# Decay scores of a linear-attention mixer: the six low levels computed as 32-wide diagonal blocks

**Profiler page.** The page is one execution under the profiler, slowest core; times in us unless marked ns, Lnnn a source line. Parts: engine busy times, 40 slices in busy tenths (PEclk is TensorE's granted clock), DMA queues, the critical chain, the costliest instruction groups (busy, mean ns, idle before and its releaser), DMA issues.

```text
span 1916.0 us, 29823 instructions
## 1 busy us (share of the span) xinstructions
PE 1823.9 (95%) x11604; PEld 1361.1 (71%) x11604; DVE 1022.4 (53%) x2155; ACT 744.5 (39%) x1542; POOL 659.2 (34%) x831
## 2 busy tenths in 40 slices
PE   4886899999999999999999999999999999999888
PEld 2575746986489845997479855997479864898457
DVE  5675365635565365645655365644656365653531
ACT  5842345133542346133452245223451335322441
POOL 2242333423353233523343232632343232532110
PEclk9897999999999999999999999999999999999789
DMA  4001000000000000000000000000000000000000
GB/s 151 11 23 45 12 2 11 1 1 23 12 1 1 12 12 12 1 1 23 12 1 1 11 13 12 1 1 22 12 1 1 1 23 1 1 1 11 1 1 11
DMA packets 20202, 23.78 MB, mean 12 GB/s; under 512 B 960, under 2 KB 18784, under 8 KB 20064
## 3 DMA queue, kind: packets, MB, share of 16 engines
q1 hardware_dynamic: 19728, 20.83, 3.4%
q0 software_dynamic: 336, 1.05, 0.2%
HBM read 17.68 MB, written 4.19 MB: 11 GB/s over the span
## 4 chain that ended last, share of the span: by engine, by line
PE 84%; DVE 4%; ACT 2%; issue 2%; POOL 1%; POOLq 0%; DVEq 0%; ACTq 0%
PE ring L1457 17%; PE ring L1442 17%; PE ring L1497 8%; PE ring L1418 7%; PE ring L1428 6%; PE ring L1594 5%; PE attn_out L1614 4%; PE ring L1552 3%; PE ring L1574 3%; PE ring L1577 2%; PE ring L1410 2%; PE ring L1597 2%; PE ring L1466 2%; PE ring L1528 1%; PE ring L1530 1%
## 5 line engine op out<-in xcount | busy, mean ns | idle before, releaser
L1203 DVE TENSOR_REDUCE maxes<-ring 128x2 f32<-128x768 f32 (+7 forms) x292 | 198.0, 735 | 91.8 <-PE ring L1577 90.9
L1127 DVE COPY_PREDICATED scores_t<-masks,ring 128x512 f32<-128x512 uint16 x224 | 160.7, 731 | 104.2 <-issue 95.3
L670 POOL TENSOR_TENSOR rstd<-mean_var,eps_and_power 128x2 f32<-128x2 f32 x96 | 19.3, 201 | 493.1 <-DVE mean_var L1050 493.1
L1497 PEld LDWEIGHTS ring<-big 128*128 128x128 f32 x1536 | 180.4, 194 | 10.8 <-issue 4.9
L1497 PE MATMUL ring<-big 128*128 128x128 f32 x1536 | 182.7, 277 | 4.4 <-POOL big L721 3.1
L721 POOL TENSOR_TENSOR big<-big,decay_blocks 128x256 f32<-128x256 f32 x192 | 141.0, 747 | 111.3 <-issue 86.5
L1457 PE MATMUL ring<-w_down,big 128*128 128x256 f32 x768 | 172.4, 380 | 0.0
L1457 PEld LDWEIGHTS ring<-w_down,big 128*128 128x128 f32 x768 | 144.5, 190 | 18.5
L693 POOL TENSOR_TENSOR mix<-mix,z_t 128x512 f32<-128x512 f32 x80 | 86.2, 1104 | 152.4 <-DVE mix L1097 152.4
L1594 PE MATMUL ring<-big 32*128 32x512 f32 (+3 forms) x1024 | 123.9, 481 | 3.4 <-issue 1.7
L894 ACT ACTIVATE big<-ring,up_bias 128x256 f32<-128x256 f32 x192 | 80.5, 470 | 99.0 <-PE ring L1442 99.0
(11 more groups left out here) (192 smaller groups left out, 3483.2 us busy)
## 6 DMA issues: line engine op xcount, KB each, us to landing
x_in<-in_x SPq DMA_DIRECT2D x8, 512.0 KB, 3.8
out<-x_z_xb SPq DMA_DIRECT2D x8, 512.0 KB, 2.9
delta<-in_x SPq DMA_DIRECT2D x7, 512.0 KB, 3.8
w_mlp<-in_wm SPq DMA_DIRECT2D x2, 1024.0 KB, 7.0
w_mlp<-in_w_exp_t SPq DMA_DIRECT2D x1, 1028.0 KB, 14.1
v_ones<-in_w_con SPq DMA_DIRECT2D x1, 1024.0 KB, 9.9
w_k<-in_wk SPq DMA_DIRECT2D x1, 512.0 KB, 7.4
rope<-in_rope POOLq DMA_DIRECT2D x1, 512.0 KB, 6.6
```

The costliest lines, as they stand in the source:

```text
L1127: ins = nc.vector.copy_predicated(scores[:, h, :, :], lmask[:, lv, :].bitcast(U16).unsqueeze(1) .to_broadcast([P, NT, P]), chunks)
L1203: nc.vector.tensor_reduce(maxes[:, t % 2, qt, 32 * gs[0] + row:32 * gs[-1] + row + 1:32], banks[:, first:last, lo:hi], AX_X, ALU.max).then ...
L1497: ins = mm(ps[:, tok], kg[:, h, tok], q[:, h, tok], start=True, stop=True)
```

**Starting point.**

| what | value |
|---|---|
| time of the profiled execution | 1917.86 us |
| its span | 1916.0 us |
| mean granted TensorE clock | 0.976 of full |
| TensorE matmul busy | 1823.9 us (95%) |
| VectorE, ScalarE, GpSimd busy | 1022.4, 744.5, 659.2 us |
| full 128x128 products of levels 0 to 5 (L1497) | 182.7 us busy, 1536 instructions |
| products of level 6, 32 columns by 32 (L1494) | 10.4 us busy, 512 instructions |
| predicated copies of the scores (L1127) | 160.7 us busy, 224 |
| key products on GpSimd (L721), of levels 2 and up | 141.0 us busy, 192 |
| chain of waits that ended last | TensorE 84%, VectorE 4%, ScalarE 2%, GpSimd 1% |

**Computes.**

```python
def step(h, xs):
    qi, ki, vi, wi = xs
    kv = ki[..., :, None] * vi[..., None, :]
    oi = jnp.einsum('bhk,bhkv->bhv', qi, h + u[None, :, :, None] * kv)
    h = h * jnp.exp(wi)[..., None] + kv
    return (h, oi)
...
x = x + attn_a(layernorm(x), ...)   # the mixer above, H = 4 heads
x = x + ffn(layernorm(x), ...)
x = x + attn_b(layernorm(x), ...)
x = x + ffn(layernorm(x), ...)
```

**Patch.** In levels 0 to 5 only the four 32x32 blocks on the diagonal of a chunk are multiplied (24x24 at s = 8, 16x16 at s = 16), each with 32, 24 or 16 key columns as weights and as many query columns streamed, written to PSUM partitions 0, 32, 64 or 96 by its place. Two heads share a bank: 32 short products fill 256 columns. The predicated copy takes 256 columns of two heads at once into a new tile `score_blocks`. Scores cleared once at the start receive these blocks in one step `place` between level 5 and level 6, four ScalarE copies of 32 partitions by 512. In level 6 the predicated copy through a mask becomes two plain copies of 32 partitions for a head. The products of queries and keys with the decay are the same instructions; steps of levels 0 to 5 are now two a level instead of four.

```diff
+SUB = 32
+SMALL = 6
+PAIRS = H // 2
...
-        return [("A", lv, h) for h in range(H)]
+        return [("A", lv, i) for i in range(PAIRS if lv < SMALL else H)]
...
-    o += level(5) + dn("M", 0, 0, 1) + level(6) + dn("M", 0, 2, 3) + [("norm", "G", 0)]
+    o += level(5) + dn("M", 0, 0, 1) + [("place",)] + level(6) + dn("M", 0, 2, 3) + [("norm", "G", 0)]
...
+def heads(lv, i):
+    return (2 * i, 2 * i + 1) if lv < SMALL else (i,)
...
+        blocks = sb("score_blocks", [P, H * NT, SUB])
...
-            def scaled_k(lv, h):
+            def scaled_k(lv, i):
                 s = LEVELS[lv]
-                if h == 0 and lv >= 2:
+                if i == 0 and lv >= 2:
                     pool.wait_ge(*after(tree_ready, lv - 1))
-                pool.wait_ge(*bank_full(("A", lv, h)))
-                if lv > 1:
-                    pool.wait_ge(*after(kg_level, (lv - 2) * H + h + 1))
-                kv = kg[:, h, :].rearrange("p (m two s) -> p m two s", two=2, s=s)[:, :, 0, :]
-                dv = dblk[lv - 1][:, h, :].rearrange("p (m two) -> p m two", two=2)[:, :, 1]
-                nc.gpsimd.tensor_tensor(kv, kv, dv.unsqueeze(2).to_broadcast([P, T // (2 * s), s]),
-                                        ALU.mult).then_inc(*one(kg_level))
+                pool.wait_ge(*bank_full(("A", lv, i)))
+                for h in heads(lv, i):
+                    if lv > 1:
+                        pool.wait_ge(*after(kg_level, (lv - 2) * H + h + 1))
+                    kv = kg[:, h, :].rearrange("p (m two s) -> p m two s", two=2, s=s)[:, :, 0, :]
+                    dv = dblk[lv - 1][:, h, :].rearrange("p (m two) -> p m two", two=2)[:, :, 1]
+                    nc.gpsimd.tensor_tensor(kv, kv, dv.unsqueeze(2).to_broadcast([P, T // (2 * s), s]),
+                                            ALU.mult).then_inc(*one(kg_level))
...
+            def blocks_placed():
+                act.wait_ge(*after(a_copied, PAIRS * SMALL))
+                if b == 0:
+                    act.wait_ge(consts.h, N_CONSTS)
+                for a in range(0, P, SUB):
+                    ins = nc.scalar.activation(scores[a:a + SUB, :, :, a:a + SUB].rearrange("p h c k -> p (h c) k"),
+                                               blocks[a:a + SUB, :, :], ACT.Copy)
+                ins.then_inc(*one(placed))
...
-            def level(lv, h):
+            def level(lv, i):
 
                 s = LEVELS[lv]
-                key = ("A", lv, h)
-                if b == 0 and lv == 0 and h == 0:
+                key = ("A", lv, i)
+                if b == 0 and lv == 0 and i == 0:
                     dve.wait_ge(*loaded(masks_in))
                     dve.wait_ge(consts.h, N_CONSTS)
                 if lv == 1:
-                    dve.wait_ge(*after(dec_ready, h + 1))
-                if lv >= 2 and h == 0:
+                    dve.wait_ge(*after(dec_ready, heads(lv, i)[-1] + 1))
+                if lv >= 2 and i == 0:
                     dve.wait_ge(*after(tree_ready, lv - 1))
                 dve.wait_ge(*bank_full(key))
-                if lv >= 1:
-                    dve.wait_ge(*after(a_copied, (lv - 1) * H + h + 1))
-
-                chunks = bank(key)[:, :].rearrange("p (c n) -> p c n", c=NT)
-                if s == P // 2:
-                    ins = nc.vector.tensor_copy(scores[0:s, h, :, s:P], chunks[0:s, :, s:P])
+                if 1 <= lv < SMALL:
+                    dve.wait_ge(*after(a_copied, copied_number(lv - 1, i)))
+
+                if lv < SMALL:
+                    n = PAIRS * NT
+                    ins = nc.vector.copy_predicated(blocks[:, i * n:(i + 1) * n, :], lmask[:, lv, :].bitcast(U16).unsqueeze(1)
+                                                    .to_broadcast([P, n, SUB]),
+                                                    bank(key)[:, 0:n * SUB].rearrange("p (n k) -> p n k", k=SUB))
                 else:
-                    ins = nc.vector.copy_predicated(scores[:, h, :, :], lmask[:, lv, :].bitcast(U16).unsqueeze(1)
-                                                    .to_broadcast([P, NT, P]), chunks)
+                    chunks = bank(key)[:, :].rearrange("p (c n) -> p c n", c=NT)
+                    for a in range(0, P, 2 * s):
+                        ins = nc.vector.tensor_copy(scores[a:a + s, i, :, a + s:a + 2 * s],
+                                                    chunks[a:a + s, :, a + s:a + 2 * s])
                 ins.then_inc(*one(a_copied))
                 if lv >= 1:
 
-                    if lv > 1:
-                        dve.wait_ge(*after(qf_level, (lv - 2) * H + h + 1))
-                    qv = qf[:, h, :].rearrange("p (m two s) -> p m two s", two=2, s=s)[:, :, 1, :]
-                    dv = dblk[lv - 1][:, h, :].rearrange("p (m two) -> p m two", two=2)[:, :, 0]
-                    nc.vector.tensor_tensor(qv, qv, dv.unsqueeze(2).to_broadcast([P, T // (2 * s), s]),
-                                            ALU.mult).then_inc(*one(qf_level))
+                    for h in heads(lv, i):
+                        if lv > 1:
+                            dve.wait_ge(*after(qf_level, (lv - 2) * H + h + 1))
+                        qv = qf[:, h, :].rearrange("p (m two s) -> p m two s", two=2, s=s)[:, :, 1, :]
+                        dv = dblk[lv - 1][:, h, :].rearrange("p (m two) -> p m two", two=2)[:, :, 0]
+                        nc.vector.tensor_tensor(qv, qv, dv.unsqueeze(2).to_broadcast([P, T // (2 * s), s]),
+                                                ALU.mult).then_inc(*one(qf_level))
 
             def states(c):
                 key = ("s", c)
@@ -1475,27 +1506,30 @@
                 pe.wait_ge(*after(mix_ready, max(BLENDS.index((n, c)) for c in range(NC)) + 1))
                 return mix[:, MIX_SLOT[n]]
 
-            def level(lv, h):
-                if lv == 0:
-                    pe.wait_ge(*after(kg_ready, h + 1))
-                    pe.wait_ge(*after(qu_ready, h + 1))
-                if lv >= 2:
-                    pe.wait_ge(*after(kg_level, (lv - 2) * H + h + 1))
-                    pe.wait_ge(*after(qf_level, (lv - 2) * H + h + 1))
-                ps = take(("A", lv, h))
-                q = qu if lv == 0 else qf
-                for c in range(NT):
-                    tok = slice(c * P, (c + 1) * P)
-                    if LEVELS[lv] == P // 2:
-                        ins = mm(ps[0:P // 2, c * P + P // 2:(c + 1) * P], kg[:, h, c * P:c * P + P // 2],
-                                 q[:, h, c * P + P // 2:(c + 1) * P], start=True, stop=True)
-                    elif LEVELS[lv] == P // 4:
-                        for at in (c * P, c * P + P // 2):
-                            ins = mm(ps[at % P:at % P + P // 4, at + P // 4:at + P // 2], kg[:, h, at:at + P // 4],
-                                     q[:, h, at + P // 4:at + P // 2], start=True, stop=True)
-                    else:
-                        ins = mm(ps[:, tok], kg[:, h, tok], q[:, h, tok], start=True, stop=True)
-                ins.then_inc(*filled(("A", lv, h)))
+            def level(lv, i):
+                s, q = LEVELS[lv], qu if lv == 0 else qf
+                for h in heads(lv, i):
+                    if lv == 0:
+                        pe.wait_ge(*after(kg_ready, h + 1))
+                        pe.wait_ge(*after(qu_ready, h + 1))
+                    if lv == 1:
+                        pe.wait_ge(*after(qf_ready, h + 1))
+                    if lv >= 2:
+                        pe.wait_ge(*after(kg_level, (lv - 2) * H + h + 1))
+                        pe.wait_ge(*after(qf_level, (lv - 2) * H + h + 1))
+                    if h == heads(lv, i)[0]:
+                        ps = take(("A", lv, i))
+                    for c in range(NT):
+                        for a in range(0, P, SUB if lv < SMALL else 2 * s):
+                            at = c * P + a
+                            if lv < SMALL:
+                                n, w = (h % 2 * NT + c) * SUB, SUB - s if s >= 8 else SUB
+                                ins = mm(ps[a:a + w, n + SUB - w:n + SUB], kg[:, h, at:at + w],
+                                         q[:, h, at + SUB - w:at + SUB], start=True, stop=True)
+                            else:
+                                ins = mm(ps[a:a + s, at + s:at + 2 * s], kg[:, h, at:at + s],
+                                         q[:, h, at + s:at + 2 * s], start=True, stop=True)
+                ins.then_inc(*filled(("A", lv, i)))
...
-                    pe.wait_ge(*after(a_copied, len(LEVELS) * H))
+                    pe.wait_ge(*after(a_copied, A_TOTAL))
+                    pe.wait_ge(*after(placed, 1))
...
+    low, high = j % SUB, q[None, 0:SUB]
+    masks = [low == high] + [(low // (2 * s) == high // (2 * s)) & (low // s % 2 == 0) & (high // s % 2 == 1)
+                             for s in LEVELS[1:SMALL]]
```

(27 more changed lines are left out.)

**Estimate beforehand.** TensorE was taken as the bound, with GpSimd next: 2.6 us won through level 3 plus 1.3 us each for levels 4 and 5 make 5.2 us a batch, about 41 us over eight, so 1882 us, range 1862 to 1900 us.

**After the run.** The kernel now needs 2.9% less time.

The changed kernel took 1867.09 us (median of 4, 1862.59 to 1870.23) beside 1922.87 us of the kernel before: a ratio of 0.9708, interval 0.9681 to 0.9734, or 55.8 us less.

A forecast was written before the change was run, and what follows sets the result against it.

The forecast's parts named there:

- TensorE is the bound in the levels: Where the change acts, TensorE was taken as the bound, busy 15.00 of 15.00 us at full granted clock.
- VectorE's halved copies bring nothing: VectorE, busy 10.30 of 15.00 us where the change acts, was to bring nothing by its shorter copies themselves.
- The pace of short products: Levels 0 to 5 on TensorE: 17.8 ns an instruction as in level 6, 128 instructions or 2.3 us a level.
- a saving of 1.3 us for each of levels 4 and 5: Levels 4 and 5 give 1.3 us each, since GpSimd needs only some 3 us of a level's 5.7.
- GpSimd's limit: At level 3 TensorE waits for GpSimd before the second pair of heads; 2.6 us won up to there.
- the two sizes: The pace, 2.3 us a level, and GpSimd's limit, 2.6 us won through level 3; together 5.2 us a batch.
- the way to a slower kernel: Short instructions in levels not delivered or overlapped: 32 ns each, 4.1 us a level, about 1948 us; chance of slower 0.05.
- The placing: Four ScalarE copies fall where ScalarE is mostly idle and their reader is far behind; no cost was put on them.

**Why the prediction was right in sign and range, and 15 us too cautious.**

The prediction was 1882 us, 41 us less than before; measured were 1867.09 us, 55.8 us less.

**What carries the gain.** It said that TensorE is the bound in the levels, and that the shorter products are the gain while VectorE's halved copies bring nothing. That is the main cause, and it is shown: with the short products alone in the old kernel it took 1866.78 us, as fast as with the whole change, and the changed kernel with full products again (its scores then not the mixer's) took 1919.07 us, ratio 0.9997 (0.9986 to 1.0007) to the kernel before. In the trace the products of levels 0 to 5 fell from 182.7 to 73.2 us of TensorE's busy time. VectorE's predicated copies fell from 160.7 to 41.5 us and 18.2 us of plain copies came. With full products that brought nothing: in the kernel before TensorE stood idle for only 4.4 us ahead of the levels' products, 3.1 of them behind GpSimd. VectorE's query products even grew from 93.3 to 135.1 us.

**The pace of short products: mis-sized.** It took 17.8 ns an instruction from level 6 of the kernel before, 2.3 us a level, and so a saving of 1.3 us for each of levels 4 and 5. Level 6 uses two of the array's four column groups (quarters of the output partitions), the change four, and level 1 took 1.30 us, about 10.2 ns an instruction. With the same products sent to two column groups (scores again not the mixer's) the pace was 16.8 ns, which shows that the groups make it. In the fifth batch levels 4 and 5 took 1.23 and 1.19 us instead of 3.57: they saved 2.3 and 2.4 us, not 1.3 each. Part of that is their size, since their products are 24 and 16 wide and the pace came from 32 wide ones; with two groups they took 1.72 and 1.70 us. The Trainium skill, "TensorEngine Tiling (Array Packing)", section Tiling Modes, has 128 by 32 as four tiles that load weights and multiply in parallel. The trace agrees that more tiles are faster, by 1.6 and not 2 times. The same page puts about 60 cycles of overhead on every matmul (section Instruction Overhead), 25 ns at 2.4 GHz as an estimate by it. If that is read as the least distance between two starts, the 10.3 ns measured here decide against it for float32 products in column groups. In the whole time the better pace showed little: the kernel with two groups took 1870.51 us, 3.4 us more than the changed one, with intervals that overlap. That kernel had none of the stops without a semaphore told below.

**GpSimd's limit: right in kind, too large.** The prediction let level 3 end 19.4 us after level 0's start, 2.6 us earlier than before, since its second pair of heads would wait for GpSimd's keys. In the fifth batch of the changed kernel level 3 ended 17.85 us after (953.43 to 971.28), 4.2 us earlier. Three things made the limit smaller: the four key products took about 3.4 us where they had taken 3.78; GpSimd came to them 14.0 us after level 0 instead of 14.5; and only the last head's 32 products stand behind the last key, 0.38 us, not the pair's. That GpSimd does bound the changed kernel is supported by a run: without one addition of 2.4 us a batch (its result lacks the MLP bias) the kernel took 1856.00 us.

**What the two sizes did to the sum.** Even with two column groups, at nearly the pace that the prediction assumed, the time was 1870.51 and not 1882 us. There, in the third batch, level 3 ended 3.9 us earlier than before (18.18 us after level 0's start) and levels 4 and 5 saved 1.85 and 1.87 us: 7.6 us a batch, where the prediction had 5.2. In the changed kernel's fifth batch the same terms came to 4.2 + 2.3 + 2.4 = 8.9 us. Over the whole kernel 6.9 us a batch arrived. That the forecast came within 15 us is in part luck: its terms were too small by more than that, and losses that it gave no price in the sum, the stops, the halved clock and waits at other steps, took some of the difference back.

**Instruction supply and clock: named as the way to a slower kernel, and met in part.** The prediction feared that four times as many instructions would not be delivered, at 32 ns each. They ran at 10.3 ns, but in three of eight batches TensorE stopped for 1.7 to 2.3 us inside level 1, with a 16 KB transfer of its instructions begun 0.4 us ahead. At the end of two of the three the granted clock fell to 0.50 for 3.4 us, and 1.4 us were lost on the next 16 products of the fourth batch; in two later batches it fell so at waits for GpSimd. The Trainium skill, "Runtime: NRT & Kernel Launch", section Instruction fetch mechanics, tells of refills in blocks of 256 instructions, hidden since the sequencer issues more slowly than they arrive. The block agrees (36 more packets for 9216 more instructions); the hiding does not hold in these stretches, by the stop. The three stops, and the seven of a kernel with one MLP product moved between levels 0 and 1 (1877.28 us), all stand 193 or 194 records of TensorE past a multiple of 256, and each ended 2.2 to 2.7 us after the start of a 16 KB packet. Where the packet had begun 2.7 us or more ahead of that point, there was no stop. So they are waits for instructions; why the packet began late in some batches and not in others stays open.

**The placing.** The four ScalarE copies took 2.5 us a batch. In the trace TensorE never stood idle ahead of the products that read the scores (0.0 us), and with the short products alone, without the copies, the kernel was no faster (1866.78 us). So, as predicted, they cost nothing that can be seen.

**The rest of the balance.** TensorE's products of the levels gave back 109.5 us, and between the two profiled executions 55.2 arrived. 23.4 us went to waits and stops ahead of them (4.4 to 27.8 us), 7.6 us to waits for VectorE's normalised rows at the transposes between levels 0 and 1, which level 0 used to cover (3.1 to 10.7 us), 4.5 us to level 7 (2.4 to 6.9 us), 7.3 us to MLP products, in part at the halved clock. The remainder, some 11.5 us, is spread over other groups. The first batch has a part in it: its clock averaged 0.64 instead of 0.88 in its levels, and from level 0 to the end of level 7 it won 4.5 us, the fifth batch 7.8 us.

**What to carry to other kernels.**

Where TensorE is the bound and only diagonal blocks of a product are wanted, compute only those, and spread them over all four column groups: the instruction count rises fourfold and the time of a level still falls to 0.36 of what it was. Take the pace for such an estimate from rows that use as many column groups as the new code will. Then look for the engine next in line before counting on it: here GpSimd had been busy for 13.4 of 15 us, and leaving out 2.4 us of its work a batch (a test, since the result then lacks a bias) brought another 11 us, where doubling the column groups had brought 3.4, with overlapping intervals. Last, a dense run of short instructions can outrun their delivery: look for idle time without a semaphore, and at which instruction it falls.

**What was not expected of the hardware.**

- Float32 products of 32 by 32 (128 rows) in four column groups went at 10.2 to 10.4 ns an instruction, in two at 16.8 to 17.8 ns, at the full granted clock.
- Two such levels close together, 256 matmuls and as many weight loads in 5 us, were followed in three batches by a stop of 1.7 to 2.3 us with no semaphore behind it. Every such stop stood 193 or 194 of TensorE's records past a multiple of 256 and ended 2.2 to 2.7 us after a 16 KB instruction packet had begun.
- A granted clock of 0.50 for 3.4 us began at the end of two of the three stops (2.29 and 2.33 us, not the one of 1.71 us), and in or behind two rows of short waits inside level 3 (1.18, 0.42 and 0.42 us; 1.12, 0.42, 0.42 and 0.24 us), but not the like waits of the fifth and eighth batch.
- VectorE's products of queries and decay waited for GpSimd's instructions. VectorE's took 486 ns on average in the kernel before and 729 ns in the changed one. With no GpSimd instruction beside it one took 0.40 to 0.43 us. All 167 of the changed kernel that took over 0.45 us ended 0.28 to 0.29 us after the end of a GpSimd instruction, whatever their start. Longest were those that began during GpSimd's additions; two of them, in the fifth batch:

```profile
963.40 4.38 DVE L1167 TENSOR_TENSOR big<-big,decay_blocks 128x256 f32<-128x256 f32 x2
```

They took 1.89 and 2.58 us, and ended 0.29 and 0.28 us after the two additions. So additions on GpSimd cost VectorE time too.
